# Gate tiles of the segment scans in PSUM, and gathers moved between the stages of three attention layers

## The diff under test

1. The gate tile moves from SBUF into PSUM: `segment_scans` takes seven of the eight PSUM banks for gate and `cp`, and makes the gate itself at its start. The gate operations at L927, L1173 and L1186 and the stage `gates` go, and so does the stage `leaky` in the second layer, which held nothing else.
2. Seven of sixteen later quads are early (36 quads, 144 chunks) in place of six of sixteen (31 quads, 124 chunks).
3. Early gathers per stage: put 6 as before, fill 14 (5 before), max 24 (14), the second layer's sum scans 24 (none). The lookup has 164 fetches (163) in the first and fourth layer and 140 in the second. The last sum has 183 direct gathers (203).

```diff
-EARLY_OF_EIGHT = (0, 3, 5)
+EARLY_OF_SIXTEEN = (0, 2, 5, 7, 9, 12, 14)
-IN_PUT, IN_FILL, IN_MAX = 6, 5, 14
+IN_PUT, IN_FILL, IN_MAX, IN_SUM = 6, 14, 24, 24
...
 def edge_dst(nc, g, name, filled, ahead):
-        gate = st0.sb("gate", [128, RUN + 1])
...
-                    v.tensor_scalar(gate[:], g.border[:], -1.0, 1.0, ALU.mult, ALU.add).then_inc(gated, 1)
...
-        segment_scans(nc, g, f"{name}_fill", filled, gate, "add", filled, None, ahead, IN_FILL)
+        segment_scans(nc, g, f"{name}_fill", filled, "add", filled, None, ahead, IN_FILL)
...
-def edge_logits(nc, g, name, el, logit, table, ring, ahead, extra=None):
+def edge_logits(nc, g, name, el, logit, table, ring, ahead, extra=None, fetches=FETCHES):
...
-                for i in range(FETCHES):
-                    if i * UNITS_ALL // FETCHES > 2:
-                        pool.wait_ge(picked, i * UNITS_ALL // FETCHES - 2)
+                for i in range(fetches):
+                    if i * UNITS_ALL // fetches > 2:
+                        pool.wait_ge(picked, i * UNITS_ALL // fetches - 2)
...
-def segment_scans(nc, g, name, values, gate, op, out_f, out_b, ahead=None, fetches=0):
+def segment_scans(nc, g, name, values, op, out_f, out_b, ahead=None, fetches=0):
...
+        banks = st.ps("banks", [128, 7, 512])[:].rearrange("p a c -> p (a c)")
+        gate, cp = banks[:, 0:RUN + 1], banks[:, 7 * 512 - 2:]
         rp = st.ps("rp", [1, 512])
-        cp = st.ps("cp", [128, 512])
...
                 q = Steps(v, dv)
+                if op == "max":
+                    q.then(v.tensor_scalar(gate, g.border[:], -BIG, None, ALU.mult))
+                else:
+                    q.then(v.tensor_scalar(gate, g.border[:], -1.0, 1.0, ALU.mult, ALU.add))
...
         def first(v, q):
-            q.mark(v.tensor_scalar(gate[:], g.border[:], -BIG, None, ALU.mult))
-            if slope is not None:
-                q.mark(v.scalar_tensor_tensor(logit[:], logit[:], slope, logit[:], ALU.mult, ALU.max))
-            q.wait()
+            q.then(v.scalar_tensor_tensor(logit[:], logit[:], slope, logit[:], ALU.mult, ALU.max))
...
-        step("leaky", first)
-        segment_scans(nc, g, f"{name}_max", logit, gate, "max", fwd, bwd, ahead, IN_MAX)
+        if slope is not None:
+            step("leaky", first)
+        segment_scans(nc, g, f"{name}_max", logit, "max", fwd, bwd, ahead, IN_MAX)
         step("exp", second)
         if mean is not None:
-            step("gates", third)
-            segment_scans(nc, g, f"{name}_sum", logit, gate, "add", fwd, bwd)
-            step("divide", fourth)
+            segment_scans(nc, g, f"{name}_sum", logit, "add", fwd, bwd, ahead, IN_SUM)
+            step("divide", third)
...
-            edge_logits(nc, g, "edge_logits", el, logit, table, ring, ahead, g.edge_own)
+            edge_logits(nc, g, "edge_logits", el, logit, table, ring, ahead, g.edge_own, FETCHES - IN_SUM)
```

More of the change, by code:

```diff
@@ L88 @@
 EPS = 1e-5
-EIGHT = 8
-EARLY_OF_EIGHT = (0, 3, 5)
-EARLY_PLACES = [k for k in range(RING // QUAD) if k % EIGHT in EARLY_OF_EIGHT]
-EARLY_AT = {c: m * QUAD for m, c in enumerate(c for c in range(RING, CS, QUAD) if c // QUAD % EIGHT in EARLY_OF_EIGHT)}
-IN_PUT, IN_FILL, IN_MAX = 6, 5, 14
+SIXTEEN = 16
+EARLY_OF_SIXTEEN = (0, 2, 5, 7, 9, 12, 14)
+EARLY_PLACES = [k for k in range(RING // QUAD) if k % SIXTEEN in EARLY_OF_SIXTEEN]
+EARLY_AT = {c: m * QUAD for m, c in enumerate(c for c in range(RING, CS, QUAD) if c // QUAD % SIXTEEN in EARLY_OF_SIXTEEN)}
+IN_PUT, IN_FILL, IN_MAX, IN_SUM = 6, 14, 24, 24
 KNOWN = CS - RING
@@ L98 @@
 assert STRIP_STEPS >= CS + STRIPS - 1 and STRIPS <= 128
-assert EARLY_CHUNKS[-1] < CS and RING // QUAD % EIGHT == 0
+assert EARLY_CHUNKS[-1] < CS and RING // QUAD % SIXTEEN == 0
 assert T <= COUNT_MASK and T + 3 * QUAD < RING and SETS >= QUAD and HOTS % QUAD == 0
@@ L888, in edge_dst @@
 def edge_dst(nc, g, name, filled, ahead):
-    with Stage(nc, g, name) as st0:
-        gate = st0.sb("gate", [128, RUN + 1])
+    with Stage(nc, g, name):
         with Stage(nc, g, f"{name}_put") as st:
@@ L896, in edge_dst @@
             tp = [st.ps(f"tp{j}", [128, 512]) for j in range(4)]
-            firsts_in, block_ready, turned, put, gated = (st.sem(n) for n in ("firsts_in", "block_ready", "turned", "put", "gated"))
+            firsts_in, block_ready, turned, put = (st.sem(n) for n in ("firsts_in", "block_ready", "turned", "put"))
             by_run = firsts[:].rearrange("p (r c) h -> p c r h", r=RUNS)
@@ L930, in _ @@
                         v.tensor_copy(filled[:, c * EP:(c + 1) * EP], tp[c % 4][:, 0:EP]).then_inc(put, 1)
-                    v.wait_ge(gated, 1)
                     v.wait_ge(put, RC)
-        segment_scans(nc, g, f"{name}_fill", filled, gate, "add", filled, None, ahead, IN_FILL)
-def edge_logits(nc, g, name, el, logit, table, ring, ahead, extra=None):
+        segment_scans(nc, g, f"{name}_fill", filled, "add", filled, None, ahead, IN_FILL)
+def edge_logits(nc, g, name, el, logit, table, ring, ahead, extra=None, fetches=FETCHES):
     UNITS_ALL, AHEAD, LEAD, PICKS, GROUP, LOWS, HIGHS = BLOCKS * RUNS, 6, 4, 8, STRIPES, 4, 5
@@ L984, in _ @@
             def _(act):
-                ahead.keep(act, FETCHES - RING)
+                ahead.keep(act, fetches - RING)
             @block.vector
@@ L1185, in third @@
         def third(v, q):
-            q.then(v.tensor_scalar(gate[:], g.border[:], -1.0, 1.0, ALU.mult, ALU.add))
-        def fourth(v, q):
             q.then(v.tensor_tensor(fwd[:], fwd[:], bwd[:], ALU.add))
```

## What the kernel has to compute

```python
e = leaky_relu(el[src] + er[dst], 0.2)          # 8 heads; the second layer bends nothing here
m = segment_max(e, dst)
e = exp(e - m[dst])
s = segment_sum(e, dst)
out = segment_sum(feat[src] * (e / s[dst]), dst)  # feat[src]: one row of 256 floats per edge
```

## Where the time went without the edit

| what | value |
|---|---|
| the three runs | 5919.96, 5903.48, 5921.72 us; median 5919.96 |
| the profiled execution | 5903.64 us |
| its span, first to last instruction | 5901.9 us |
| busy: PE / DVE / POOL / ACT | 4011.8 / 2786.7 / 1705.2 / 904.9 us |
| mean granted clock of TensorE | 0.831 of full speed |
| bytes moved | 734.29 MB, mean 124 GB/s |

### Profiler output for the unedited kernel

The page is one execution under the profiler, slowest core; times in us unless marked ns, Lnnn a source line. Parts: engine busy times, 40 slices in busy tenths (PEclk is TensorE's granted clock), DMA queues, the critical chain, the costliest instruction groups (busy, mean ns, idle before and its releaser), DMA issues. The chain is left out here.

```text
span 5901.9 us, 68186 instructions
## 1 busy us (share of the span) xinstructions
PE 4011.8 (68%) x18036; PEld 2838.3 (48%) x18037; DVE 2786.7 (47%) x6624; ACT 904.9 (15%) x1972; POOL 1705.2 (29%) x1518
## 2 busy tenths in 40 slices
PE   0581982757417678666998999989953925627549
PEld 0451652434205446433676766767643913425337
DVE  4674756127487775686002011020051236667658
ACT  0200001210000012147002021020131400000012
POOL 2476750147628700100000000000004056757400
PEclk9895995558758888798998999989966968969759
DMA  3264982325619900024542433414312224735300
GB/s 115 87 225 128 368 292 65 99 72 177 212 51 317 289 16 16 4 88 178 166 126 75 132 104 96 132 59 135 96 64 73 67 61 137 223 103 171 107 31 19
DMA packets 476276, 734.29 MB, mean 124 GB/s; under 512 B 67999, under 2 KB 349147, under 8 KB 471574
## 3 DMA queue, kind: packets, MB, share of 16 engines
q1 hardware_dynamic: 339515, 504.54, 26.3%
q0 software_dynamic: 81376, 175.99, 10.3%
q10 hardware_dynamic: 55154, 51.01, 2.5%
HBM read 594.23 MB, written 136.80 MB: 124 GB/s over the span
## 5 line engine op out<-in xcount | busy, mean ns | idle before, releaser
L744 PE MATMUL gin_up_sums<-gin_ring,gin_acc 125*128 125x250 f32 (+1 forms) x4000 | 1069.5, 427 | 23.2 <-ACTq L777 23.2
L744 PEld LDWEIGHTS gin_up_sums<-gin_ring,gin_acc 125*128 125x128 f32 x4000 | 755.7, 189 | 331.4 <-ACTq L777 24.2
L726 DVE BATCH_NORM_STATS2 gin_up_stat<-gin_mlp_z x160 | 77.8, 486 | 1160.5 <-ACT gin_mlp_z L774 1160.5
L2310 POOL IOTA two_seats_pid<- 125x1 f32 x1 | 0.1, 137 | 1617.4 <-ACTq L2307 1617.4
L2907 PE MATMUL edge_sum_part<-edge_ring_rows,edge_sum_hot 128*125 x832 | 237.7, 443 | 106.4 <-DVE edge_sum_hot L1705 106.2
L3033 POOL DMA_INDIRECT edge_ring_rows<-edge_table,src_e x203 | 245.1, 1207 | 167.9 <-POOLq L3023 106.4
L3263 PE MATMUL adj_counts_part<-adj_counts_far,adj_counts_low 128*128 128x325 bf16 x1032 | 210.6, 340 | 101.2 <-DVE adj_counts_far L3244 44.2
L2907 PE MATMUL loops_sum_part<-loops_ring_rows,loops_sum_hot 128*125 x832 | 221.5, 429 | 61.2 <-DVE loops_ring_rows L1304 58.7
L2907 PEld LDWEIGHTS edge_sum_part<-edge_ring_rows,edge_sum_hot 128*125 128x125 f32 x832 | 175.7, 219 | 168.4 <-issue 137.4
L2907 PE MATMUL gat_sum_part<-gat_ring_rows,gat_sum_hot 128*125 x832 | 206.2, 401 | 31.1 <-DVE gat_ring_rows L1304 19.7
L2907 PEld LDWEIGHTS loops_sum_part<-loops_ring_rows,loops_sum_hot 128*125 128x125 f32 x832 | 167.6, 206 | 114.9 <-issue 75.9
(11 more groups left out here) (809 smaller groups left out, 7616.2 us busy)
## 6 DMA issues: line engine op xcount, KB each, us to landing
gin_ring<-gin_adj SPq DMA_DIRECT2D x100, 937.5 KB, 4.8
gin_ring<-gin_adj SPq DMA_DIRECT2D x100, 625.0 KB, 3.9
edge_sum_own<-edge_attr_in SPq DMA_DIRECT2D x97, 512.0 KB, 5.7
gin_adj<-adj_counts_tile SPq DMA_DIRECT2D x25, 1562.5 KB
gat_sum_ef<-edge_attr_t_in SPq DMA_DIRECT2D x128, 256.0 KB
gat_gat_held<-edge_attr_t_in SPq DMA_DIRECT2D x64, 256.0 KB
pre<-gat_gat_held ACTq DMA_DIRECT2D x124, 128.0 KB, 2.6
gat_ring_rows<-pre SPq DMA_DIRECT2D x31, 512.0 KB
```

The lines of the kernel that those rows point to most:

```text
L726: v.bn_stats(statf[:, bass.ds(i * 12 + (h * 6 + f * UNITS * 6), 6)], z1f[:, nodes(i, h, f * N)]).then_inc(stats, 1)
L744: mm = pe.matmul(sums[h][k][:, 0:n * P].rearrange("p (t n) -> p t n", n=P), acc[:, t, k * 128:(k + 1) * 128], ring[0:P, q, 0:n, c * P:(c + ...
L2310: pool.iota(pid[:], pattern=[[0, 1]], base=0, channel_multiplier=1, allow_small_or_imprecise_dtypes=True).then_inc(made, 1)
```

## Measured

Change in run time: -1.8%.

The changed kernel takes 5810.22 us (median of 4 runs, 5806.12 to 5815.47) against 5911.72 for the kernel before in the same comparison: ratio 0.9823, 95% interval 0.9809 to 0.9837. The forecast was 5788 us, with a range of 5755 to 5835. The profiled execution took 5815.47 us (span 5813.7), the one before 5903.64 (span 5901.9).

A forecast was written before the change was run, and what follows sets the result against it. POOL's gathers were taken to set the pace nearly everywhere, 1.25 us each. Fill 0, max -31, lookup -26, sum scans +1, last sums -18 -25 -25 gave -124: 5903.64 to 5780, plus 8: 5788 us, range 5755 to 5835.

The forecast's parts named there:

- rivals 1 and 2: 1: POOL stays held up beside the scans, 5904, 5%; 2: a scan reads PSUM more slowly, 5936 at twice time, 3%.
- Gate: Scan stages: writing the gate into PSUM takes 3.5 us, on VectorE's path ahead of the first scan.
- Max, lookups and sum scans: Three max stages -31 us, the lookups -26, the second layer's sum scans +1.
- The tail of 9.9 us behind the lookup's last gather: Risk that the lookup's delay after its last gather also comes in each scan stage: 5826 us.
- Fill: Three fill stages: 0 us, the nine added gathers being hidden by the scans.
- Last sums: 20 direct gathers fewer in each layer's last sum: -18 us first layer, -25 second, -25 fourth.
- full DMA engines had carried PE's pace early on: First layer's last sum: DMA share over 1 carried PE's full pace at 382 GB/s, so -18 us.
- rival 3: Last sums do not follow, DMA engines full: gain 0 in first layer, 10 in second; 5821 us, 10%.
- where I kept 53: Second layer's last sum: 53 us of gather time lost beside VectorE's additions, taken to stay the same after the change.
- The 8 us that I added: Half of the 16 us by which the three runs' median exceeded the profiled execution, added to 5780.
- the forecast 124: Whole kernel: gain summed over fills, max stages, lookups, sum scans and last sums, -124 us from 5903.64.
- +2.5 and -28.75: Lookups: one gather more in first and fourth layer, 2.5 us together; 23 fewer in the second, 28.75 less.

The follow-up runs named there:

- experiments 2 and 3: 2: changed kernel with the gate tile back in SBUF, 5936.31 us; 3: changed kernel with the old early share and old gather counts, 5883.09 us.
- experiment 6: Changed kernel whose first layer's last sum loads edge features only for three steps; that sum took 274.2 us in place of 283.8.
- experiment 9: Changed kernel whose fourth layer reloads the node features only after its last sum's last matmul; one run, 5817.13 us.
- experiment 5: The kernel before, unaltered, profiled a second time; one run, 5923.27 us.
- experiment 4: Changed kernel with six of sixteen groups early in place of seven, new counts beside the scans kept; 5781.37 us, ratio 0.9769 to the kernel before.
- experiment 2: Changed kernel with only the gate tile put back in SBUF; 5936.31 us, ratio 1.0033 to the kernel before.

## Review

### Why the prediction was right, and where it was off

The range held, and so did the mechanism: experiments 2 and 3 show that the gate's place alone frees POOL, and rivals 1 and 2 fall (scans of 6.75 to 6.88, as before; no gather over 0.96 beside them). By its steps, against the profiled executions: the sum gave 5779.6, the profiled execution took 5815.47, 35.8 more.

- *Gate:* 3.5 taken, 3.50 measured.
- *Max, lookups and sum scans:* -31 - 26 + 1 = -56 forecast, -55.3 measured. The tail of 9.9 us behind the lookup's last gather, put down as a risk for the scan stages, did not come there.
- *Fill:* 0 forecast. From the put stage's first instruction to the lookup's it was -0.1 us in the first layer, -0.2 in the second, +0.9 in the fourth, 0.6 in all. VectorE ends it, as forecast:

```profile
251.05 3.50 DVE L1098 TENSOR_SCALAR gat_dst_fill_banks<-border 128x3201 f32<-128x3201 f32 x1 [2.68 <-PEq L167]
...
272.54 0.27 DVE L1017 CAST gat_logits_pieces<-gat_el 125x208 bf16<-125x208 f32 x1 [0.96 <-PEq L167]
```

- *Last sums:* -18 - 25 - 25 = -68 forecast, -52.2 measured; this is the term that was mis-sized, by 15.8 us. The first layer gave 10.2. There I argued that full DMA engines had carried PE's pace early on and so would later; they did not (26.70 of 30 us from 740), and experiment 6 shows that the feature loads were the bound. Here rival 3 (no gain) was half right; in the second layer, where it put the gain at 10, it was not. The fourth gave 19.8 because the reload, which the earlier end of POOL's work moves onto the last gathers, delays them (experiment 9). The second gave 22.2: the loss beside its additions stayed about whole, 183 x (1.57 - 1.25) = 59 us where I kept 53. In the second profile of the change this sum gave 25.5 (349.2 to 323.7), so that layer's miss is within the spread; those of the first and fourth layer are not.
- *What the profile of before hid:* 14.0 us of the difference between the two profiled executions is the clock in the expert network of one execution of before (experiment 5). The 8 us that I added are the gap between that execution and the median of before (5911.72), so they took up part of it.

Together these are 15.8 + 0.6 + 14.0 + 0.7 (maxima, lookups and sum scans) = 31.1; the other 4.7 lie in stages that the change does not touch. Between the medians the gain was 101.5, 22.5 short of the forecast 124, which is about what remains of the 35.8 without the clock. The larger errors all point the same way and none hid another, so the range did not hold by luck.

What the prediction did not ask is whether the larger early share pays. It counted 20 gathers out of each last sum (-68), and took the lookups' +2.5 and -28.75 as the net of the larger share and of the new counts; by experiment 4 these 20 gathers alone cost each lookup 24 to 26 us, where POOL ends last, and save less behind.

### What to carry to other kernels

Where VectorE holds GpSimd's gathers up, moving one of its two SBUF inputs to PSUM may free the queue for the price of one write; look for the gather that lasts as long as the VectorE instruction beside it. Before moving work between two stages that one engine bounds, price it in both: a gather costs its 1.25 us where that engine ends last, and saves it only while nothing else, here the DMA engines, is close behind. And profile the kernel before twice: a stage that the change does not touch shows how far one execution can be off.

### What the runs showed of the hardware that I had not expected

- What holds POOL is not any VectorE work on SBUF: a reciprocal over 3200 columns, SBUF to SBUF, 20.15 us, left the gathers at 0.95, while the gate written into SBUF, 1.83 us, stretched one to 2.03, and two-input additions of 3.49 stretched theirs to 3.69 and 3.22. The Trainium skill (SBUF — State Buffer, section Who interferes with whom) infers that a `tensor_tensor`, which takes only the read interface of the port pair shared with GpSimd, does not stop the writing of descriptors. The gathers beside such additions, and those of 13.54 and 6.41 us beside the scans of experiment 2, were held up all the same. But each gather here also reads its row numbers from SBUF (`src_e`), and no run tells whether this read or the writing of descriptors is what waits; so the 14.02 us, which the prediction set against that inference, do not settle it.
- A write of 3201 columns into PSUM took 3.50 us where SBUF took 1.83, but the scan that reads them took 6.75 from either place.
- The granted clock of an unchanged stage can differ between executions of one kernel: 0.74 and 0.50 in experiment 5, where the stage took 211.4 and 224.8 us. The four runs with five of sixteen had mean clocks of 0.834 to 0.845 and times of 5805 to 5762 us, the highest clock with the shortest time.
